# Projection and output stages of three attention layers: per-sequence loops unrolled with two buffers, splitting moved between engines, staging copy dropped

### What is the reference?

```python
# nested (layers 2 and 4); x is [4, 1024, 128]
for e in range(4):                      # 256 rows each
    xe = x[:, e*256:(e+1)*256, :]
    xn = layernorm(xe, norm_w, norm_b)  # m = 128, 64, 32, 16
    q, k, v = (xn[..., :m] @ w[:, :m].T + b for w, b in ...)
attn = softmax(einsum('bhqd,bhkd->bhqk', q, k) * d**-0.5)     # 8 heads of 16
attn_out = einsum('bhqk,bhkd->bhqd', attn, v).transpose(0, 2, 1, 3).reshape(b, t, d)
out = attn_out[:, rows_of_e, :m] @ o_w[:m, :m].T + o_b[:m]    # padded with zeros
return out + x
# The kernel also normalises the stream ahead of each layer, so the nested
# layer normalises twice; its residual "first" is the once normalised stream.

# wide (layer 3): 16 heads of 8
q = x @ Wq.T / sqrt(128);  k = x @ Wk.T;  v = x @ Wv.T
out = softmax(q k^T) v;  return out @ Wff.T + bff
```

### What was edited?

In the project stage, the statistics of all four sequences are taken first, and the Fori loops become Python loops, with two buffers for the normalised tiles (h), their transposes (h_t), the parts of q and k, and two semaphores for the stores. ScalarE writes the high part of q and k straight from PSUM; VectorE subtracts it from PSUM to get the remainder (for the wide layer ScalarE also rounds the second part and VectorE makes the third). The copies q_t and k_t go away. ScalarE adds the nested residual as a scale of (1 + rstd) and a shift of (-mean x rstd) per row, in place; GpSimd computes these factors and adds only the output bias. The fills of ones and padding move from GpSimd's memsets to ScalarE, which now writes all the padding columns, 16 or 24 of 32 for a head, with ones. TensorE turns two sequences ahead, and turns sequence b + 2 after it has projected b; its projections wait for the bank to be free of b - 1. In the output stage the mixed heads lie in the order [sequence, tile, feature], so TensorE turns them without a staging copy, again with two buffers and two sequences ahead.

Lines removed from the project and output stages stand in the kernel above and are not repeated in the diff; "..." marks what is left out.

```diff
@@ -30,6 +30,7 @@
...
+        self.one = ctx.enter_context(nc.sbuf_tensor("one", [P, 1], F32))
...
+            pool.memset(core.one[:], 1.0).then_inc(filled, 1)
...
@@ -367,13 +369,13 @@
...
-        self.mixed = core.sbuf(ctx, "mixed", [P, self.total, TILES, self.gw])
+        self.mixed = core.sbuf(ctx, "mixed", [P, B, TILES, D])
...
-        self.parts_out = core.sem("parts_out")
+        self.parts_out = [core.sem(f"parts_out{k}") for k in range(2)]
...
@@ -412,35 +414,42 @@
...
     NW = len(w) - 1
+    STATS = 2 * TILES
+    FACTORS = 10 if masked else 2
+    last_sem = last_cut if hd.parts == 3 else rest_cut
+    LASTS = 1 if hd.parts == 3 else 2
     with ExitStack() as ctx:
         sb = lambda name, shape, dtype=F32: core.sbuf(ctx, name, shape, dtype)
...
+        stats, moments = sb("stats", [P, B, TILES, 6]), sb("moments", [P, B, TILES, 2])
+        padded, rstd = sb("padded", [P, B, TILES]), sb("rstd", [P, B, TILES])
...
+            second, both = sb("second", [P, B, TILES]), sb("both", [P, B, TILES])
+            grow, fall = sb("grow", [P, B, TILES]), sb("fall", [P, B, TILES])
+        h = sb("h", [P, 2, TILES, D])
+        h_t = sb("h_t", [P, 2, T])
+        parts = [sb(n, [P, 2, hd.parts, T], hd.kind) for n in ("q_cut", "k_cut")]
         rest = sb("rest", [P, 2, T]) if hd.parts == 3 else None
...
@@ -455,118 +464,122 @@
...
+                def store(b):
                     for n, dram in enumerate((hd.q_parts, hd.k_parts)):
...
+                        sp.wait_ge(last_sem, (2 * b + n + 1) * LASTS)
                         for part in range(hd.parts):
...
+                            dst = dram[b * hd.groups:(b + 1) * hd.groups, :, :, part].rearrange(
                                 "g s h e t -> (g s h) e t")
...
+                            sp.dma_start(dst, hd.plain(parts[n][:, b % 2, part, :])).then_inc(parts_out[b % 2], 16)
                 store(0)
...
+                store(1)
+                sp.wait_ge(ones_set, hd.SLOTS)
+                sp.wait_ge(parts_out[0], 32 * hd.parts)
                 for n in range(2):
                     hd.load(sp, n)
...
+                for b in range(2, B):
+                    store(b)
             @block.gpsimd
             def _(pool):
...
+                def factors(b):
+                    done = b * FACTORS
+                    power = core.minus_half[:, 0:TILES]
+                    pool.wait_ge(counted, (b + 1) * STATS)
...
+                def add_bias(b):
+                    pool.wait_ge(*((grown, (b + 1) * TILES) if masked else (normed, (b + 1) * TILES)))
                     for i in range(TILES):
                         m = experts(masked, 0, TILES)[i // 2][2] if masked else D
...
+                        row = x[:, b * TILES + i, 0:m]
+                        pool.tensor_tensor(row, row, out_bias[:, 0:m], ALU.add).then_inc(biased, 1)
+                for b in range(B):
+                    factors(b)
                 pool.wait_ge(w_in, 16 * NW)
...
+                for b in range(B):
+                    add_bias(b)
+                pool.wait_ge(biased, B * TILES)
             @block.vector
             def _(dve):
...
+                def moments_of(b):
                     for i in range(TILES):
...
+                        dve.bn_stats(stats[:, b, i, :], x[:, b * TILES + i, :]).then_inc(counted, 1)
+                    dve.wait_ge(counted, b * STATS + TILES)
+                    for i in range(TILES):
+                        dve.bn_aggr(moments[:, b, i, :], stats[:, b, i, :]).then_inc(counted, 1)
+                def normalise(b):
+                    dve.wait_ge(counted, (b + 1) * STATS)
+                    dve.wait_ge(factored, b * FACTORS + (7 if masked else 2))
+                    wait_past(dve, turned, (b - 1) * chunks)
+                    factor = both if masked else rstd
+                    for i in range(TILES):
+                        dve.tensor_scalar(h[:, b % 2, i, :], x[:, b * TILES + i, :], moments[:, b, i, 0:1],
+                                          factor[:, b, i:i + 1], ALU.subtract, ALU.mult).then_inc(normed, 1)
+                def cut_rest(b, n):
+                    for c in range(chunks):
+                        done = 4 * b + 2 * n + c
+                        dve.wait_ge(high_cut, done + 1)
+                        high = hd.plain(parts[n][:, b % 2, 0, cols(c)])
+                        whole = bank[:, 2 + 2 * n + c, :]
+                        if hd.parts == 2:
+                            wait_past(dve, parts_out[b % 2], b // 2 * 32 * hd.parts)
+                            dst = parts[n][:, b % 2, 1, cols(c)]
+                        else:
+                            wait_past(dve, last_cut, 2 * b + n - 1)
+                            wait_past(dve, second_cut, 2 * b + n - 1)
+                            dst = rest[:, n, cols(c)]
+                        if masked:
+                            bias = (q_bias, k_bias)[n]
+                            dve.scalar_tensor_tensor(dst, whole, bias[:], high, ALU.add,
+                                                     ALU.subtract).then_inc(rest_cut, 1)
+                        else:
+                            dve.tensor_tensor(dst, whole, high, ALU.subtract).then_inc(rest_cut, 1)
+                def cut_last(b, n):
+                    dve.wait_ge(second_cut, 2 * b + n + 1)
+                    wait_past(dve, parts_out[b % 2], b // 2 * 32 * hd.parts)
+                    dve.tensor_tensor(parts[n][:, b % 2, 2, :], rest[:, n, :], parts[n][:, b % 2, 1, :],
+                                      ALU.subtract).then_inc(last_cut, 1)
...
+                moments_of(0)
+                moments_of(1)
+                normalise(0)
+                moments_of(2)
+                moments_of(3)
+                normalise(1)
+                dve.wait_ge(w_in, 16 * NW)
+                for b in range(B):
+                    cut_rest(b, 0)
+                    cut_rest(b, 1)
+                    if hd.parts == 3:
+                        cut_last(b, 0)
+                    if b + 2 < B:
+                        normalise(b + 2)
+                    store_values(b)
+                    if hd.parts == 3:
+                        cut_last(b, 1)
             @block.scalar
             def _(act):
...
+                def ones(dst, shape):
+                    source = core.ident[:, 0:1].unsqueeze(2).broadcast_to([P] + shape)
+                    return act.activation(dst, source, ACT.Identity, bias=core.one[:], scale=0.0)
+                def copy_turned(b):
                     for c in range(chunks):
...
+                        act.wait_ge(turned, b * chunks + (c + 1))
+                        wait_past(act, projected, (b - 1) * 6)
+                        dst = h_t[:, b % 2, cols(c)]
...
+                def grow_rows(b):
+                    act.wait_ge(factored, (b + 1) * FACTORS)
+                    act.wait_ge(normed, (b + 1) * TILES)
+                    for i in range(TILES):
+                        row = x[:, b * TILES + i, :]
+                        act.activation(row, row, ACT.Identity, bias=fall[:, b, i:i + 1],
+                                       scale=grow[:, b, i:i + 1]).then_inc(grown, 1)
+                def cut_high(b, n):
+                    wait_past(act, parts_out[b % 2], b // 2 * 32 * hd.parts)
+                    for c in range(chunks):
+                        act.wait_ge(projected, b * 6 + (2 * n + c + 1))
+                        dst, src = parts[n][:, b % 2, 0, cols(c)], bank[:, 2 + 2 * n + c, :]
+                        if masked:
+                            act.activation(dst, src, ACT.Identity, bias=(q_bias, k_bias)[n][:]).then_inc(high_cut, 1)
+                        else:
+                            act.activation(dst, src, ACT.Copy).then_inc(high_cut, 1)
+                def cut_second(b, n):
+                    act.wait_ge(rest_cut, 4 * b + 2 * n + 2)
+                    act.activation(parts[n][:, b % 2, 1, :], rest[:, n, :], ACT.Copy).then_inc(second_cut, 1)
+                def fill_pads(b):
+                    pads = hd.values[:, b * hd.groups:(b + 1) * hd.groups].rearrange(
+                        "p g i (j r) -> p (g i j) r", r=32)[:, :, hd.width:32]
+                    ones(pads, [hd.groups * TILES * hd.GROUP, 32 - hd.width]).then_inc(pads_set, 1)
+                for k in range(hd.SLOTS):
+                    ones(hd.k_stack[:, k], [hd.slabs, T]).then_inc(ones_set, 1)
+                act.wait_ge(w_in, 16 * NW)
+                copy_turned(0)
+                copy_turned(1)
+                for b in range(B):
+                    if masked:
+                        grow_rows(b)
+                    for n in range(2):
+                        cut_high(b, n)
+                    if hd.parts == 3:
+                        cut_second(b, 0)
+                    if b + 2 < B:
+                        copy_turned(b + 2)
+                    if hd.parts == 3:
+                        cut_second(b, 1)
```

(116 more changed lines are left out.)

143 lines of the change are left out of this document (18 added, 125 removed).

### Where does the old version spend its time?

The page is one execution under the profiler, slowest core; times in us unless marked ns, Lnnn a source line. Parts: engine busy times, 40 slices in busy tenths (PEclk is TensorE's granted clock), DMA queues, the critical chain, the costliest instruction groups (busy, mean ns, idle before and its releaser), DMA issues. The chain is left out here.

```text
span 3489.2 us, 54392 instructions
## 1 busy us (share of the span) xinstructions
PE 3009.2 (86%) x19914; PEld 1749.3 (50%) x19914; DVE 2549.8 (73%) x3990; ACT 2145.4 (61%) x3771; POOL 274.4 (8%) x373
## 2 busy tenths in 40 slices
PE   6757999848999999856999979979999777769998
PEld 4533444422333333332444457668888555558886
DVE  5657999389999999556999434447777777767776
ACT  2214888515988888712888711228888444458887
POOL 0060000050000000050000001020000000020000
PEclk9956999767999999955999968969999888879999
DMA  1042221021000010033221010021111000021111
GB/s 27 5 100 52 38 38 20 5 83 27 20 20 20 20 21 19 2 65 91 38 38 20 2 26 1 0 61 47 46 46 46 5 1 0 1 74 46 46 46 58
DMA packets 76544, 115.13 MB, mean 33 GB/s; under 512 B 13552, under 2 KB 38160, under 8 KB 76304
## 3 DMA queue, kind: packets, MB, share of 16 engines
q1 hardware_dynamic: 76304, 111.97, 13.6%
HBM read 85.72 MB, written 25.43 MB: 32 GB/s over the span
## 5 line engine op out<-in xcount | busy, mean ns | idle before, releaser
L729 DVE TENSOR_REDUCE nested_a_halves<-banks 128x2 f32<-128x1024 f32 x512 | 617.3, 1222 | 62.5 <-PE banks L825 59.4
L779 ACT ACTIVATE nested_a_p<-banks 128x512 f32<-128x512 f32 x1024 | 553.7, 597 | 116.1 <-PE banks L855 97.1
L729 DVE TENSOR_REDUCE wide_a_halves<-banks 128x2 f32<-128x1024 f32 x512 | 593.4, 1216 | 33.3 <-PE banks L825 33.3
L779 ACT ACTIVATE wide_a_p<-banks 128x512 f32<-128x512 f32 x1024 | 554.0, 598 | 45.2 <-PE banks L855 33.9
L1524 DVE TENSOR_TENSOR mix_e_h_low<-mix_e_h,mix_e_h_high 128x512 fp32r<-128x512 f32 x512 | 349.6, 688 | 174.9 <-ACT mix_e_h_high L1630 166.9
L1647 ACT ACTIVATE mix_e_h<-banks,mix_b_folded 128x512 f32<-128x512 f32 x512 | 353.7, 691 | 103.4 <-PE banks L1701 103.0
L868 PE MATMUL banks<-nested_a_p,nested_values 128*32 128x256 f32 x4096 | 326.5, 398 | 0.0
L868 PE MATMUL banks<-wide_a_p,wide_values 128*32 128x256 f32 x4096 | 321.4, 392 | 0.0
L1630 ACT ACTIVATE mix_e_h_high<-mix_e_h 128x512 fp32r<-128x512 f32 x512 | 319.3, 624 | 0.0
L825 PE MATMUL banks<-nested_k_stack,nested_q_stack 48*128 48x512 f32 x1024 | 270.6, 523 | 39.0 <-DVE nested_a_halves L729 20.9
L855 PE MATMUL banks<-nested_q_stack,nested_k_stack 50*128 50x512 f32 x1024 | 252.0, 422 | 10.9 <-ACT nested_a_p L779 9.9
(11 more groups left out here) (366 smaller groups left out, 4469.3 us busy)
## 6 DMA issues: line engine op xcount, KB each, us to landing
mix_e_gate<-mix_gates_t SPq DMA_DIRECT2D x128, 256.0 KB, 3.1
nested_q_stack<-nested_q_parts SPq DMA_DIRECT2D x96, 128.0 KB
nested_q_parts<-nested_p_q_cut SPq DMA_DIRECT2D x16, 512.0 KB
nested_k_parts<-nested_p_k_cut SPq DMA_DIRECT2D x16, 512.0 KB
nested_k_stack<-nested_k_parts SPq DMA_DIRECT2D x32, 256.0 KB
wide_q_stack<-wide_q_parts SPq DMA_DIRECT2D x192, 32.0 KB
nested_k_stack<-nested_k_parts SPq DMA_DIRECT2D x32, 128.0 KB
mix_raw_w<-L_ffn_w_t SPq DMA_DIRECT2D x8, 512.0 KB, 7.6
```

The costliest lines, as they stand in the source:

```text
L729: dve.tensor_reduce(halves[:, half, i, 2 * a:2 * a + 2], bank[:, at:at + 2, :], AX, ALU.max).then_inc(maxed, 1)
L779: act.activation(p[:, kt % 4, j, :], bank[:, ST + n % RING, :], ACT.Exp, scale=scale).then_inc(probs, 1)
```

### How long did it take before?

| what | us |
|---|---|
| median of 3 runs | 3489.55 |
| lowest, highest | 3488.01, 3509.23 |
| the profiled execution | 3490.88 |
| its span | 3489.2 |
| PE busy in the span | 3009.2 (86%) |
| DVE busy | 2549.8 (73%) |
| ACT busy | 2145.4 (61%) |
| POOL busy | 274.4 (8%) |
| mean granted TensorE clock | 0.886 |

### Did it help?

Faster: a run takes 3.5% less time than it did.

The median time went from 3495.64 us to 3377.14 us (four runs each); the ratio is 0.9652, with a 95% interval of 0.9605 to 0.9699. The profiled execution took 3372.65 us, its span is 3370.9 us, 118.3 us under that of before.

The account below looks back on a forecast made before the run. No engine was full; TensorE's own pace would remain. Project waits (95 us), copies (8 to 12) and output waits (about 15), less a few for code fetching, gave about 110: 3489.6 less 110 is 3380 us, range 3345 to 3420.

Parts of the forecast that it names:

- TensorE's idle time between sequences: Project and output stages: no engine is full, TensorE idles between sequences on single buffers; its own pace, about 15 us, remains.
- two causes stood behind the waits: Project stages: VectorE waiting for q's stores, 70.4 us nested, and GpSimd's memset, eight normalisations in 13.34 us, cause most waits.
- a way to slower: Project stages: GpSimd's bias additions slow VectorE; with shared queues, 10 us lost per stage gives about 3515 us; slower: 0.01.
- The project term: Three project stages: tile waits fall from 127.6 to 32 us, gaining 95; hidden copies of transposes gain 8 to 12.
- waits for the copied transposes: Project stages: copies between transposes and projection are hidden, about 1 us a sequence, 12 times: 8 to 12 us.
- 24 for the first sequences: Project stages: the first sequence's wait stays in each of three stages, about 8 us each, 24 in all.
- 8 behind the three-part split: Wide layer's project stage: transposes two ahead wait behind the three-part split, taking another 8 us off the gain.
- the shared queues: Denser stores and stack loads share DMA queues, attend starts late; with bias additions, about 3515 us; slower: 0.01.
- The output term: Output stages: waits of 1.65 and some 0.6 us go, 12 sequences less the first ones: about 15 us.
- The clock it left outside the sum: Output stages: more than about 15 us is gained if the clock rises in the denser work; no size given.
- fetching unrolled code: Against the gains stand a few microseconds of fetching unrolled code.

### Why was the prediction right, and which of its terms were not?

The change made the kernel 118 us faster (3495.6 to 3377.1 us, ratio 0.965), where 3380 us had been predicted. What a run differs by from the changed kernel is counted from 3372.7 us. Three causes carry it, each shown by a run. In the project stages, 90.6 us shorter in the traces, the second buffer for the parts of q and k is the largest: taken away alone, it gave back 40 us of stage time and 35 us of the median. The fills moved from GpSimd to ScalarE are next: put back alone, they gave back 21 us of stage time and 21 us of the median. The output stages became 37 us shorter; the old one put back in all three layers gave back 36.5 us of stage time and 40 us of the median. With both causes of the project stages undone 65 us came back, so some 26 us belong to the rest (two buffers for tiles and transposes, statistics ahead, the high part cut by ScalarE, the residual moved, the copies of q and k dropped); those were not tried one by one.

**That TensorE's idle time between sequences was what could be won: right in the nested layers, and less so in the wide one.** The projection of a nested sequence and its transposes took about 14.5 us after the change, beside 15 predicted, TensorE's work in the nested project stages ran without a visible gap from there on, and ScalarE's new work (the high parts, the residual, the fills) hid beneath it. In the wide layer TensorE was busy for 32.9 us of its 64.0, less than ScalarE (37.5) and VectorE (43.2): there the three-part split sets the pace.

**That two causes stood behind the waits: right, for about two thirds.** The prediction named the wait until a store had landed and the stretch of VectorE beside GpSimd's memsets. The runs give them 40 and 21 of the 90.6 us, and they nearly add up (61.8 alone, 64.6 together). Beside memsets of 6.92, 0.56 and 5.25 us, eight normalisations of one group lasted 13.34 us before the change and 12.24 with the memsets put back, and 2.13 without them. Before the change one single normalisation of the eight took 6.84 us and ended with the first memset, while the shortest took 0.33. The Trainium skill, in "SBUF — State Buffer", section "SBUF: two separate sides", says that the port pair that VectorE and GpSimd share is an exclusive lock and not a split of bandwidth: of a GpSimd operation and a VectorE operation in a mode that uses two ports, the one that starts first holds the pair for its whole length and the other fully blocks. The 6.84 us agree with a block for the whole of a memset; in which mode the normalisations ran, no row shows. The same section says that within the engine side only this pair causes contention, and eight normalisations that began while ScalarE was filling the wide layer's stack took 2.14 us, which agrees. The additions of the bias that stayed on GpSimd, a way to slower that the prediction had named, stretched nothing seen beside them in the first nested layer: the split of half a k took 0.75 us beside them and without them, and the eight normalisations that began beside one took the 2.13 us.

**The project term was 105 us (95 for waits, 10 for copies) and measured 90.6.** Its parts, from the two traces:

| part of the three project stages, us | predicted gain | measured |
|---|---|---|
| waits for normalised tiles, 127.6 to 46.7 | 95 | 80.9 |
| waits for the copied transposes, 10.7 to 0 | 8 to 12 | 10.7 |
| TensorE busy in the stages, 160.6 to 144.3 | 0 | 16.3 |
| wait of TensorE for the next stage, 24.2 to 41.1 | 0 | -16.9 |
| sum | 105 | 91.0 |

Three steps failed. The waits for tiles that stay had been put at 32 us, 24 for the first sequences and 8 behind the three-part split. They are 46.7: 28.0 for the first sequences, 5.8 behind the split, and 13.0 for the second sequences, now turned before the first projection, which wait 4.3 us in each layer and had been put at nothing. TensorE's own work had been left at its old pace and became 16.3 us shorter, at a granted clock of 0.54, 0.71 and 0.54 in place of 0.51, 0.65 and 0.51. And the sum ended with TensorE's last projection, while the stage ends with SyncE's last issue. That wait, 16.9 us more than before, is the larger part of the missing gain. In the changed kernel SyncE puts the loads of two stack slots ahead of the stores of the last sequences: in the first nested layer the last sequence's two pairs of DMAs took 14.17 and 5.54 us to issue, where the six pairs before them took 1.2 to 2.9 us, and SyncE ended 12.7 us behind TensorE. With the second slot's loads issued in the next stage the wait fell from 41.1 to 12.3 us and the kernel took 3340 us, 32 us less than the changed one. The prediction had the shared queues only as a way to end slower. The same order cost the old kernel: with nothing but that reordering it took 3472 us instead of 3497, and VectorE's wait for a store fell from 21.1 to 10.8 us.

**The output term was 15 us and measured 37.** The prediction counted waits of 1.65 and 0.6 us at nine of twelve sequences. That is 20 us by its own numbers; 15 is nine times 1.65 alone. The clock it left outside the sum, as "more". Measured, TensorE's idle time in the three stages fell by 20 us. Before, it waited 1.6 to 2.2 us at every sequence for VectorE's staging copy, 7.0 us in the first nested stage and 7.3 in the wide one; the wait for the copied transposes was small, 0.2 and 0.8 us in those stages. And the clock rose. The granted clock of the two nested output stages went from 0.60 and 0.63 to 0.87 and 1.00, and TensorE's busy time for the same 288 matmuls of all three stages fell from 56.1 to 38.6 us. So 17 of the 37 us are shorter matmuls and 20 are waits. With the old output stage put back the clock of the nested ones was 0.66 and 0.65 again. The Trainium skill, in "TensorE: Matmul & The Clock Gate", section "What's actually happening", has the array's clock set by how busy TensorE has been recently; the fuller nested stages and their higher clock agree with that. The pauses are not the whole of it: the wide output stage had them too before the change and ran at 0.92, and no run here changed the pauses without changing the work around them.

**That the total came out right is in good part luck.** The two terms missed by 14 us too much and 22 too little. Their sum was 120 us, and the prediction took some 10 off for fetching unrolled code, although it called that a few microseconds. No run shows such a cost: at the entry of the first nested and the wide project stage VectorE waited 1.25 and 0.97 us before, and 1.25 and 1.00 after. In its place the nested attend stages grew by 10 us, at a lower granted clock, for a reason that stays open. The gain was 118 us where 110 had been forecast; that the time itself lies within 3 us of the forecast is also because the runs before had a median 6 us above the one that it started from.

### What carries over to other kernels?

Follow a stage to the engine that ends it, and count the engine that issues DMAs among them: loads for later, put ahead of a stage's last stores in one queue, held up both the single-buffered kernel and the double-buffered one, and moving half of them was worth 25 and 32 us. A term for waits taken away from TensorE should be given twice, once at the pace of before and once at the full clock, since work that closes up may run at the higher level (4.08 us became 2.18 here). Look whether a fill on one engine stretches the instructions of the engine beside it: eight normalisations took 2.14 us beside ScalarE's fill in the wide layer, and 12.24 and 13.34 us beside GpSimd's memsets in the nested one.

### What did the hardware show that had not been expected?

- Issuing a DMA is not always a fixed cost. SyncE issued two stores of 512 KB in 1.2 to 2.9 us while the first nested project stage ran, and in 14.17 us once the loads of two stack slots (20 loads, 3.1 MB) and the third sequence's four stores stood ahead; with the loads of one slot ahead, the same two took 1.17 us. The engine that issues was held, and with it the end of the stage.
- The clock in the nested projections did not rise with continuous work alone: in the first nested layer after the change the profile shows TensorE at work without a pause from 181.6 to 233.3 us, and the projection of k took 4.37, 4.37, 2.41 and again 4.37 us a sequence; the granted clock of the stage was 0.54.
- What a missing buffer costs need not show where tiles are awaited. With a single buffer for the parts the three project stages grew by 40.4 us, of which TensorE's waits for tiles are 4.2 (46.7 to 50.9), its wait for the next stage 27.5 (41.1 to 68.6), its waits for a bank not yet read 5.5, and its longer work 3.2.
